# Graph layers on one core: target loads on SP, a tile's joins on Pool, first Chebyshev products woven between linear layers

**Profiler page.** One profiled execution on the slowest core, in us unless ns is written; L12 is line 12 of the kernel. 1 busy time (PEld: TensorE's weight loads), 2 busy tenths in 40 slices (PEclk: granted clock), 3 DMA queues, 4 the chain that ended last, 5 costly groups with the idle time before them and its releaser, 6 DMA issues.

```text
span 990.3 us, 24783 instructions
## 1 busy us (share of the span) xinstructions
PE 868.0 (88%) x9002; PEld 549.0 (55%) x9002; DVE 686.6 (69%) x1594; ACT 303.8 (31%) x704; POOL 81.7 (8%) x162
## 2 busy tenths in 40 slices
PE   2248888888886975899999999999999999999997
PEld 1137777777776625554545555545545555455454
DVE  4869999999992246456756757667668566576664
ACT  0436767676763262211111122111111221111111
POOL 3511212121202000000000000000000000000000
PEclk9999999999997565699999999999999999999999
DMA  7245545454542110000000000000000000000001
GB/s 226 78 144 157 163 140 174 131 179 136 167 121 51 54 32 1 1 1 1 1 1 1 1 2 1 1 1 1 1 1 2 1 1 1 1 2 1 1 4 29
DMA packets 37317, 49.67 MB, mean 50 GB/s; under 512 B 19103, under 2 KB 23491, under 8 KB 37255
## 3 DMA queue, kind: packets, MB, share of 16 engines
q1 hardware_dynamic: 26322, 42.95, 13.6%
q0 software_dynamic: 4224, 1.90, 1.6%
q10 hardware_dynamic: 6708, 3.97, 1.4%
HBM read 42.21 MB, written 6.59 MB: 49 GB/s over the span
## 4 chain that ended last, share of the span: by engine, by line
PE 58%; DVE 1%; ACT 1%; issue 1%
PE ps L1302 49%; PE ps L1285 4%; PE ps L1320 3%; PE ps L945 1%; DVE sum L1485 1%; ACT other L1414 0%; ACT hN L1401 0%; ACT bB L1401 0%; DVE ua L1545 0%; DVE ua L1523 0%; DVE hc L1548 0%
## 5 line engine op out<-in xcount | busy, mean ns | idle before, releaser
L1302 PE MATMUL ps<-C,vs 125*128 125x500 f16 (+1 forms) x2625 | 515.4, 352 | 0.0
L1302 PEld LDWEIGHTS ps<-C,vs 125*128 125x128 f16 x2625 | 240.7, 98 | 239.6 <-issue 2.1
L1414 ACT ACTIVATE other<-ps 64x250 f32<-64x250 f32 (+1 forms) x195 | 71.5, 367 | 436.2 <-PE ps L1302 435.1
L629 DVE TENSOR_TENSOR hot<-digits,iotas 128x2560 f16<-128x2560 f16 x125 | 185.1, 1483 | 14.4 <-PE ps L696 8.6
L1485 DVE TENSOR_TENSOR sum<-ps,other 64x250 f32<-64x250 f32 (+1 forms) x195 | 79.1, 405 | 132.9 <-ACT other L1414 130.9
L696 PE MATMUL ps<-hot 128*128 128x125 f16 x1250 | 95.7, 222 | 32.3 <-DVE hot L629 31.2
L743 ACT ACTIVATE C<-ps 125x625 f32 (+1 forms) x125 | 89.8, 719 | 70.3 <-PE ps L696 67.2
L696 PEld LDWEIGHTS ps<-hot 128*128 128x128 f16 x1250 | 76.6, 99 | 44.4 <-ACT C L743 23.6
L506 ACT ACTIVATE C<-ps 125x500 f32 (+3 forms) x175 | 88.4, 539 | 13.2 <-PE ps L485 13.2
L479 PE MATMUL ps<-hs,C 125*128 125x129 f16 x625 | 70.4, 222 | 16.1 <-ACT stageh L513 15.6
L572 POOL DMA_DIRECT2D dk<-in_dst_dram x100 | 54.7, 548 | 172.0 <-issue 172.0
(11 more groups left out here) (178 smaller groups left out, 661.6 us busy)
## 6 DMA issues: line engine op xcount, KB each, us to landing
fx<-in_edge_attr_dram SPq DMA_DIRECT2D x50, 352.0 KB, 3.6
fx<-in_edge_attr_dram SPq DMA_DIRECT2D x25, 384.0 KB, 3.9
fx<-in_edge_attr_dram SPq DMA_DIRECT2D x25, 320.0 KB, 3.5
key_dram<-keyf SPq DMA_DIRECT2D x4, 512.0 KB, 9.0
key_dram<-keyf ACTq DMA_DIRECT2D x4, 512.0 KB, 7.9
dk<-in_dst_dram POOLq DMA_DIRECT2D x50, 5.5 KB, 3.3
xa<-in_x_dram SPq DMA_DIRECT2D x1, 781.2 KB
h_dram<-xca SPq DMA_DIRECT2D x1, 781.2 KB
```

What stands on the lines that cost most here:

```text
L629: return nc.vector.tensor_tensor(nc_to, digit.unsqueeze(3).broadcast_to([P, blocks, 2, P, HALF]), both_iotas.unsqueeze(1).broadcast_to([P, ...
L1302: last = nc.tensor.matmul(ps[:, at:at + kn * T], source[:, k * 2 * D:(k + 1) * 2 * D], b.C[:, k * s.NP + k0 * T:k * s.NP + (k0 + kn) * T], ...
L1414: last = nc.scalar.activation(other[n % 2][to_row:to_row + D, 0:w], ps[row:row + D, at + k * T:at + k * T + w], ACT.Copy)
```

**Starting point.**

| | before |
|---|---|
| time, median of 3 runs | 994.66 us (993.51 to 994.88) |
| profiled execution: time, span | 992.13 us, 990.3 us |
| busy share: PE, DVE, ACT, POOL | 88%, 69%, 31%, 8% |
| busy in 100 to 300 us: DVE, PE | 97%, 84% |
| granted TensorE clock, 390 to 410 us | 0.50 |
| granted TensorE clock, 410 to 420 us, then | 0.84, 1.00 |

**Computes.**

```python
edge_index = jnp.stack([src, dst])
h = jnp.maximum(_layernorm(x, axis=-1), 0.0)
# first layer: mean over the edges of a node, then two linear layers with batch norm
msg = h[src] + edge_attr_64
agg_sum = segment_sum(msg, dst, N)
deg = segment_sum(ones, dst, N)
h1 = (1.0 + eps) * h + agg_sum / jnp.maximum(deg, 1.0)[:, None]
h1 = relu(batchnorm(h1 @ W1 + b1)); x = x + relu(batchnorm(h1 @ W2 + b2))
# second layer: three Chebyshev convolutions of order 6
h = jnp.maximum(_layernorm(x, axis=-1), 0.0)
def cheb_conv(x, W, b):
    Tx0, Tx1 = x, propagate(x)
    out = Tx0 @ W[0] + Tx1 @ W[1]
    for k in range(2, 6):
        Tx2 = 2.0 * propagate(Tx1) - Tx0
        out = out + Tx2 @ W[k]
        Tx0, Tx1 = Tx1, Tx2
    return out + b
g = relu(cheb_conv(h, V1, c1)); g = relu(cheb_conv(g, V2, c2)); g = relu(cheb_conv(g, V3, c3))
x = x + g + h
```

**Patch.** SP loads the targets as well as the features: it reads a tile's four start positions once and issues four target loads, then the four feature loads. Pool, which issued the target loads, makes the joins of tiles 0 to 22 with three operations each (sum of halves, plus features, times 1/degree); VectorE keeps the two one-column operations for the degree, now both after block 3. The last two tiles are joined as before. In the first Chebyshev layer the products with C of chunks 0 and 1 are issued in groups of four source tiles between the linear layers' chunks (`begin`), beginning three chunks after the chunk they read, and not all behind them.

```diff
 def load_targets(sp, s, b, A, firsts, odd, q):
     dk, landed = (b.dk0, b.dk1)[odd], (q.dk_in0, q.dk_in1)[odd]
     for j, n in enumerate(FC):
-        first = sp.value_load(b.starts[0:1, ds(i * len(FC) + j, 1)], min_val=0, max_val=s.E - P * n)
-        sp.dma_start(dk[:, FAT[j]:FAT[j] + n], A.dst[ds(first, P * n)].rearrange("(p c) -> p c", p=P)
+        sp.dma_start(dk[:, FAT[j]:FAT[j] + n], A.dst[ds(firsts[j], P * n)].rearrange("(p c) -> p c", p=P)
                      ).then_inc(landed, 16)
...
     def sync(sp):
         def load(i, odd):
+            sp.wait_ge(q.rel_made, i + 1)
+            firsts = firsts_of(sp, s, b, i)
+            load_targets(sp, s, b, A, firsts, odd, q)
             sp.wait_ge(q.feats_used, i + 1)
-            load_features(sp, s, b, A, i, odd, q)
+            load_features(sp, s, b, A, firsts, odd, q)
         by_pairs(sp, load)

     def gpsimd(pool):
         nc.gpsimd.memset(block_pads(s, b), 0.0).then_inc(q.zeros_set, 1)
-        def load(i, odd):
-            pool.wait_ge(q.rel_made, i + 1)
-            load_targets(pool, s, b, A, i, odd, q)
-        by_pairs(pool, load)
+        def join(i, odd):
+            stage, h = (b.stagef0, b.stagef1)[odd], b.stageh
+            pool.wait_ge(q.sums_staged, i + 2)
+            nc.gpsimd.tensor_tensor(h[:, 0:D], h[:, 0:D], h[:, D:2 * D], ALU.add).then_inc(q.pool_own, 1)
+            pool.wait_ge(q.feats_staged, i + 2)
+            pool.wait_ge(q.pool_own, 2 * i + 1)
+            nc.gpsimd.tensor_tensor(stage[:, :], stage[:, :], h[:, 0:D], ALU.add).then_inc(q.pool_own, 1)
+            pool.wait_ge(q.rdeg_made, i + 1)
+            pool.wait_ge(q.pool_own, 2 * i + 2)
+            nc.gpsimd.tensor_tensor(stage[:, :], stage[:, :], b.rdeg[:, 1:2].broadcast_to([T, D]),
+                                    ALU.mult).then_inc(q.sums_joined, 1)
+        pool.sem_inc(q.sums_joined, 1)
+        join(0, 0)
+        with pool.Fori(1, (G - 1) // 2) as pair:
+            join(2 * pair - 1, 1)
+            join(2 * pair, 0)
...
+        def degree_of(i):
+            dve.wait_ge(q.sums_staged, i + 2)
+            dve.wait_ge(q.sums_joined, i + 1)
+            nc.vector.tensor_scalar(b.rdeg[:, 0:1], b.stageh[:, 2 * D:], HSCALE, 1.0, ALU.mult,
+                                    ALU.max).then_inc(q.join_own, 1)
+            dve.wait_ge(q.join_own, i + 1)
+            nc.vector.reciprocal(b.rdeg[:, 1:2], b.rdeg[:, 0:1]).then_inc(q.rdeg_made, 1)
+
         def tile(i, odd, pair, joins=True):
             for g in range(NG):
                 group(i, odd, g)
...
-                if joins and g == 2:
-                    join_sums(nc, s, b, dve, i - 2, q)
                 if joins and g == 3:
-                    join_features(nc, s, b, dve, i - 2, odd, q)
-                if joins and g == 4:
-                    mean_of(nc, s, b, dve, i - 2, odd, q)
+                    degree_of(i - 2)
...
+            def begin(c):
+                k0, kn = s.chunks[c]
+                main(0, 1, 0, range(k0, k0 + kn))
+                main(0, 1, 1, range(k0, k0 + kn))
             for n in range(NCH):
                 turn_input(0, n)
                 if n:
                     linear(0, 0, n - 1)
+                if n >= 3:
+                    begin(n - 3)
             linear(0, 0, NCH - 1)
-            for k in range(0, ready, CHUNK):
-                main(0, 1, 0, range(k, k + CHUNK))
-                main(0, 1, 1, range(k, k + CHUNK))
+            for n in range(NCH - 3, NCH - 2):
+                begin(n)
```

More of the change, by code:

```diff
@@ L270, in _ @@
             sp.wait_ge(starts_made, 1)
+            early = [firsts_of(sp, s, b, i) for i in range(2)]
             for i in range(2):
-                load_features(sp, s, b, A, i, i, q)
+                load_targets(sp, s, b, A, early[i], i, q)
+            for i in range(2):
+                load_features(sp, s, b, A, early[i], i, q)
             sp.wait_ge(h_stored, 16)
@@ L311, in _ @@
                     bass.IndirectOffsetOnAxis(ap=b.rowidx[0:T, j:j + 1], axis=0)).then_inc(gathered[j], 16)
-            pool.wait_ge(starts_made, 1)
-            for i in range(2):
-                load_targets(pool, s, b, A, i, i, q)
             for j in range(NB):
@@ L529, in join_sums, with join_features @@
     nc.vector.tensor_scalar(b.rdeg[:, 0:1], h[:, 2 * s.D:], HSCALE, 1.0, ALU.mult, ALU.max).then_inc(q.join_own, 1)
-def join_features(nc, s, b, dve, i, odd, q):
+def join_features(nc, s, b, dve, i, odd, q, own):
     dve.wait_ge(q.feats_staged, i + 2)
-    dve.wait_ge(q.join_own, 4 * i + 2)
+    dve.wait_ge(q.join_own, own + 2)
     stage = (b.stagef0, b.stagef1)[odd]
@@ L538, in join_features, with mean_of @@
     nc.vector.reciprocal(b.rdeg[:, 1:2], b.rdeg[:, 0:1]).then_inc(q.join_own, 1)
-def mean_of(nc, s, b, dve, i, odd, q):
-    dve.wait_ge(q.join_own, 4 * i + 4)
+def mean_of(nc, s, b, dve, i, odd, q, own):
+    dve.wait_ge(q.join_own, own + 4)
     stage = (b.stagef0, b.stagef1)[odd]
@@ L562, in counts_sems, with firsts_of, load_targets, load_features @@
              "feats_staged", "sums_staged", "sums_joined", "join_own", "agg_stored", "feats_in0", "feats_in1",
-             "dk_in0", "dk_in1", "rel_made", "hots_made", "feats_used", "dve_own", "pool_own")
+             "dk_in0", "dk_in1", "rel_made", "hots_made", "feats_used", "dve_own", "pool_own", "rdeg_made")
     return record(**{n: sem(n + tag) for n in names})
-def load_targets(sp, s, b, A, i, odd, q):
+def firsts_of(sp, s, b, i):
+    return [sp.value_load(b.starts[0:1, ds(i * len(FC) + j, 1)], min_val=0, max_val=s.E - P * n)
+            for j, n in enumerate(FC)]
+def load_targets(sp, s, b, A, firsts, odd, q):
     dk, landed = (b.dk0, b.dk1)[odd], (q.dk_in0, q.dk_in1)[odd]
     for j, n in enumerate(FC):
-        first = sp.value_load(b.starts[0:1, ds(i * len(FC) + j, 1)], min_val=0, max_val=s.E - P * n)
-        sp.dma_start(dk[:, FAT[j]:FAT[j] + n], A.dst[ds(first, P * n)].rearrange("(p c) -> p c", p=P)
+        sp.dma_start(dk[:, FAT[j]:FAT[j] + n], A.dst[ds(firsts[j], P * n)].rearrange("(p c) -> p c", p=P)
                      ).then_inc(landed, 16)
-def load_features(sp, s, b, A, i, odd, q):
+def load_features(sp, s, b, A, firsts, odd, q):
     D, fx, landed = s.D, (b.fx0, b.fx1)[odd], (q.feats_in0, q.feats_in1)[odd]
     for j, n in enumerate(FC):
-        first = sp.value_load(b.starts[0:1, ds(i * len(FC) + j, 1)], min_val=0, max_val=s.E - P * n)
         sp.dma_start(fx[:, FAT[j] * D:(FAT[j] + n) * D].rearrange("p (c d) -> p c d", d=D),
-                     A.edge_attr[ds(first, P * n), :].rearrange("(p c) d -> p c d", p=P)).then_inc(landed, 16)
+                     A.edge_attr[ds(firsts[j], P * n), :].rearrange("(p c) d -> p c d", p=P)).then_inc(landed, 16)
 def sorted_counts(nc, s, b, A, q):
@@ L661, in tile @@
                     hots(i, g - 1)
-                if joins and g == 2:
-                    join_sums(nc, s, b, dve, i - 2, q)
                 if joins and g == 3:
-                    join_features(nc, s, b, dve, i - 2, odd, q)
-                if joins and g == 4:
-                    mean_of(nc, s, b, dve, i - 2, odd, q)
+                    degree_of(i - 2)
         dve.sem_inc(q.rel_made, 2)
-        dve.sem_inc(q.sums_joined, 1)
         tile(0, 0, 0, False)
@@ L677, in vector @@
         for i in (G - 2, G - 1):
+            own = G - 2 + 4 * (i - (G - 2))
             join_sums(nc, s, b, dve, i, q)
-            join_features(nc, s, b, dve, i, i % 2, q)
-            mean_of(nc, s, b, dve, i, i % 2, q)
+            join_features(nc, s, b, dve, i, i % 2, q, own)
+            mean_of(nc, s, b, dve, i, i % 2, q, own)
     def tensor(pe):
@@ L876, in next_tile @@
             join_sums(nc, s, b, dve, i, q)
-            join_features(nc, s, b, dve, i, 0, q)
-            mean_of(nc, s, b, dve, i, 0, q)
+            join_features(nc, s, b, dve, i, 0, q, 4 * i)
+            mean_of(nc, s, b, dve, i, 0, q, 4 * i)
         dve.sem_inc(q.sums_joined, 1)
```

**Forecast.** It took the count stage's VectorE-TensorE loop to set each tile's period of about 9.7 us. 994.7 - 4.6 - 1 = about 989 us, stated as 990 us, 8 in 10 between 984 and 1003.

**Outcome.** The kernel now needs 1.0% more time.

The changed kernel takes 1003.40 us (median of 4 runs, 1000.69 to 1006.79) against 994.09 us before: a ratio of 1.0103, 95% interval 1.0075 to 1.013. It is slower, by 1%.

What follows compares the result with a forecast made beforehand.

Steps and rivals of the forecast that it cites:

- 4.6 us in the count stage: Count stage: three small passes per tile leave VectorE; 23 tiles times 0.20 us saved on the loop give 4.6 us.
- 1 us in the Chebyshev start: Chebyshev start: woven products fill three TensorE waits of 0.76 us, 2.3 us, but only 1 us is counted.
- The loads run two tiles ahead.: Count stage: loads are issued two tiles before use; the prediction's sum gave them no cost.
- The first join and the degree leave the loop: 0.20 us per tile.: Count stage: these VectorE passes held back block 3 by 0.20 us per tile; off the loop, 23 tiles save 4.6 us.
- the way to slower: Count loop: Pool's passes stop VectorE's two-input compares, 0.71 us against 0.20 saved, +11.7 us, near 1005 us; slower 0.35.
- The last chunk's linear product moves back, so I count 1 us.: Chebyshev start: product moves back several us, delaying maximum, bound and first sums; of 2.3 us filled waits, 1 us counted.

**Why the prediction was wrong.**

The forecast was 990 us, faster by 4.6 us in the count stage and 1 us in the Chebyshev start. The kernel took 1003.40 us against 994.09 us.

**The main cause is SP's feature loads, which now leave in a burst that meets ScalarE's store.** SP reads a tile's four start positions ahead of its wait for the feature buffer, so four loads leave within 1.89 us where they took 4 us, in the very moment in which ScalarE stores a tile's mean. The store lands late, ScalarE's copy of the next feature sums waits for it (32.9 us in all from 100 to 310 us, 1.8 us before), and behind that copy wait ScalarE's further copies, TensorE's feature products and last block of counts, and so VectorE's next tile. This one edit, made alone in the kernel before, gave 1005.35 us; the whole change with only the joins put back on VectorE still took 1003.61 us; the whole change with the loads held back until the store had landed gave 993.39 us, and the tile's period fell from 10.31 to 9.79 us.

**"The loads run two tiles ahead."** This is the step that failed: by it the moved loads were given no cost. It is true of the loads' own consumers: neither trace records a wait for a load from 100 to 310 us. But the loads delayed another transfer, the store, which had only some 3.5 us before its consumer in the kernel before (207.18 to 210.72). A row that could have warned stood in that trace: ScalarE had already waited for this store three times, up to 1.0 us. The question that was not put is what else is in flight when the moved loads leave.

**"The first join and the degree leave the loop: 0.20 us per tile."** The loop is the chain that sets a tile's period, from VectorE's one-hots through TensorE's products to the next tile. Both operations did leave it, but the term came to nothing, since Pool's passes lengthen VectorE's compares on the same loop: one block of one-hots (`hot`) from 1.48 to 1.61 us and one `oe` compare from 0.88 to 1.00 us, 0.25 us in all. With the store's collision removed, the period is 9.79 us with Pool's joins and 9.75 us with VectorE's (993.39 and 991.97 us). The mechanism was named as the way to slower, with 0.71 us on the loop and an end near 1005 us. That this lies close to the measured time is luck: the mechanism is worth 1 to 2 us, and the rest of the loss has another cause. It was mis-sized, for a compare is lengthened by 0.12 to 0.13 us, not by the length of a Pool pass: the passes begin beside one compare, last until 0.18 us after its end, and cost only the next compare, so most of a recorded pass reads as waiting. The Trainium skill, "SBUF — State Buffer", section "Who interferes with whom", says that a VectorE instruction with two SBUF inputs contends with a GpSimd instruction that reads SBUF. The traces agree: blocks take 1531 ns in the mean beside Pool's passes and 1482 ns without them, and that a pass ends only behind the compare fits the exclusive hold that the section describes.

**The start of the count stage** was not in the sum. SP issues eight target loads, 3.9 us, ahead of the features of the first two tiles, and the first compare came only after SP's last load: at 62.27 and not 58.30 us. With the later loads held until the store has landed and these first loads put back as before, the kernel took 989.49 us in place of 993.39 us, and the first compare came at 58.06 us.

**"The last chunk's linear product moves back, so I count 1 us."** The woven products alone, in the kernel before, gave 988.99 us against 994.02 us: 5 us, so this term was mis-sized. The waits were filled as forecast, and TensorE, dense sooner, was granted 2.4 GHz (0.94 of its clock from 402.45 us on, where the kernel before had 0.50) about ten us earlier: a chunk's turn went from 1.22 to 0.61 us and its linear product from 1.22 to 0.70 us. The last chunk's linear product, feared for what hangs on it, did move back, to an end at 413.49 us from 410.95 us, but its chain stayed ahead of TensorE, which ran without a gap to the first turn of the sums.

Put together from the medians, the meeting with the store costs 10.0 us, the start 3.9 us and Pool's joins 1.4 us, and the weave gives back 5.0 us: 10.3 us, beside 9.3 us measured.

Not settled: the 1.8 us between the last store and the Chebyshev start, which is 83.3 to 83.6 us in the three traces with Pool's joins and 81.5 to 82.7 us in the five without. Some 0.7 us of it lies ahead of the next stage's first loads, which leave 3.14 us after that store and not 2.42 us (2.8 to 3.1 us with Pool's joins, 2.0 to 2.5 us without). Nothing was run for it, and its cause stays open.

**What to carry to other kernels.**

A load that is issued sooner, or closer to its neighbours, is not free because its own consumer is far away: look for a small transfer in the same moment, for which an engine waits, and at the slack of that wait. If there is one, let the bulk loads wait until it has landed; here the bulk had nearly two tiles of time and the store 3.5 us. Before work is moved to Pool beside a VectorE that is full of two-input operations, count the lengthening of VectorE's operations that are on the loop against what is taken from it.

**What the runs showed of the hardware that had not been expected.**

- A store of 31 KB by ScalarE landed within 1.75 us when the feature loads were held back (203.41 to 205.16). Amid four feature loads issued within 1.89 us, 1.4 MB in all, the copy behind it started 6.31 us after its issue (206.75 to 213.06), with 2.54 us of waiting.
- Two-input Pool passes over 125x64 f32 values take 0.89 to 1.52 us beside VectorE's compares, where the operations they replace took 218 to 249 ns on VectorE. The compares lose 0.12 to 0.13 us to a pass.
- Reading a start position into a register is dear to SP: in the kernel before, eight reads and loads took 10.04 us to issue, and eight loads alone take 4.44 us after: by the difference some 0.7 us a read, an estimate.
